# POOL's weight subtractions and scalings, each waiting on a semaphore for the one in front

### What does this kernel compute?

```python
def _smooth_quant_linear(x, w):
    amax_x = jnp.max(jnp.abs(x), axis=0)
    amax_w = jnp.max(jnp.abs(w), axis=0)
    s = jnp.sqrt(jnp.maximum(amax_x, EPS) / jnp.maximum(amax_w, EPS))
    s = jnp.maximum(s, EPS)
    xs = x / s
    ws = w * s
    ...
    return x_q @ w_q.T * x_scale * w_scale.T

def _L0_ffn_ref(x, Wg, Wu, Wd, Wr, temperature):
    ...
    weights = _golden_weights(x, Wr, temperature)
    gate = jnp.einsum('btd,edf->betf', x, Wg)
    up = jnp.einsum('btd,edf->betf', x, Wu)
    h = jax.nn.silu(gate) * up
    e_out = jnp.einsum('betf,efd->betd', h, Wd)
    out = jnp.einsum('bte,betd->btd', weights, e_out)
    return out

x = _layernorm(x + _L0_attn_ref(...), axis=-1)
x = _layernorm(x + _L0_xattn_ref(x, fside_BxS2xS2_0, ctx_1024), axis=-1)
x = _layernorm(x + _L0_ffn_ref(x, ...), axis=-1)
```

### What was edited?

Each of POOL's subtractions now adds one to `w_ready`, and POOL waits for that count before it goes on to the next; so do the four scalings with `w_scaled`. Before, only the last piece of a slice or of a scaling added one, and nothing made one piece wait for the piece in front. All that wait for these semaphores count in pieces now (36 a turn, not 9; 4 a scaling, not 1) and wait for the same pieces as before. The wait for the high part comes once a slice and not once a piece.

```diff
         SPLITS = 2 * KF + 1
+        PIECES = SPLITS * KD
...
-                sp.wait_ge(w_ready, SPLITS * w - 1)
+                sp.wait_ge(w_ready, PIECES * w - KD)
                 for i in range(2):
                     sp.dma_start(raw[i][:], views[i][w % E]).then_inc(w_in[i], 16)
-                sp.wait_ge(w_ready, SPLITS * w)
+                sp.wait_ge(w_ready, PIECES * w)
...
                     if j == 0:
-                        pe.wait_ge(w_ready, SPLITS * w + 2 * f + 2)
+                        pe.wait_ge(w_ready, PIECES * w + 2 * KD * (f + 1))
...
                 if j == 0:
-                    pe.wait_ge(w_ready, SPLITS * (w + 1))
+                    pe.wait_ge(w_ready, PIECES * (w + 1))
...
                     if at == (5 if i else 6):
-                        dve.wait_ge(w_scaled, q + 1)
+                        dve.wait_ge(w_scaled, KD * (q + 1))
...
             def split(w):
 
+                n = PIECES * w
                 for i, (which, cols) in enumerate(split_slices()):
+                    pool.wait_ge(w_hi_ready, SPLITS * w + i + 1)
                     for k in range(KD):
-                        pool.wait_ge(w_hi_ready, SPLITS * w + i + 1)
-                        last = nc.gpsimd.tensor_tensor(w_lo[which][:, k, cols], raw[which][:, k, cols],
-                                                       w_hi[which][:, k, cols].bitcast(F32), ALU.subtract)
-                    last.then_inc(w_ready, 1)
+                        nc.gpsimd.tensor_tensor(w_lo[which][:, k, cols], raw[which][:, k, cols],
+                                                w_hi[which][:, k, cols].bitcast(F32), ALU.subtract).then_inc(w_ready, 1)
+                        n = n + 1
+                        pool.wait_ge(w_ready, n)
 
             def scale_weights(u, i):
...
                 for t in range(KD):
-                    last = nc.gpsimd.tensor_tensor(w[:, t, :], w[:, t, :], w_row[:, 0:width], ALU.mult)
-                last.then_inc(w_scaled, 1)
+                    nc.gpsimd.tensor_tensor(w[:, t, :], w[:, t, :], w_row[:, 0:width], ALU.mult).then_inc(w_scaled, 1)
+                    pool.wait_ge(w_scaled, KD * q + t + 1)
```

### What does the profiler show before the change?

How to read it: one execution, slowest core, us unless ns; L and a number is a source line. 1 busy time by engine, 2 the same in 40 slices (tenths; PEclk the granted TensorE clock), 3 DMA queues, 4 the chain that set the end, 5 groups by cost and what they waited for, 6 DMA issues and landing times.

```text
span 2218.4 us, 27891 instructions
## 1 busy us (share of the span) xinstructions
PE 2049.6 (92%) x10008; PEld 1685.6 (76%) x10016; DVE 1269.7 (57%) x2650; ACT 756.7 (34%) x1661; POOL 511.4 (23%) x756
## 2 busy tenths in 40 slices
PE   7799999999999999644899998999999999999997
PEld 5578888888888888532678776877877888888886
DVE  5577777777777777787555446436455322222224
ACT  4344444444444444333223222222232222212221
POOL 1211221111221112013134033213320333113330
PEclk9899999999999999965899999999999999999999
DMA  5100000000000000210110121011102110011101
GB/s 182 44 13 14 13 13 12 13 12 25 0 25 5 20 0 1 72 42 29 57 57 35 42 67 57 1 57 57 57 1 95 57 57 30 27 57 57 57 0 38
DMA packets 50628, 83.18 MB, mean 37 GB/s; under 512 B 2816, under 2 KB 14976, under 8 KB 50560
## 3 DMA queue, kind: packets, MB, share of 16 engines
q1 hardware_dynamic: 50560, 82.27, 10.8%
HBM read 78.07 MB, written 4.19 MB: 37 GB/s over the span
## 4 chain that ended last, share of the span: by engine, by line
PE 45%; DVE 6%; ACT 1%; issue 1%; DMA 0%; DVEq 0%; SPq 0%
PE down_bank L88 5%; PE down_bank L90 5%; PE down_bank L89 5%; PE gate_bank L88 5%; PE gate_bank L90 5%; PE gate_bank L89 5%; PE up_bank L90 5%; PE up_bank L88 5%; PE up_bank L89 5%; DVE res L1844 1%; DVE route L1764 1%; DVE late_amax L1659 1%; DVE h_lo L1836 1%; DVE res L1689 1%; PE side_bank L1406 1%
## 5 line engine op out<-in xcount | busy, mean ns | idle before, releaser
L1834 DVE TENSOR_TENSOR h<-up_bank,silu 128x512 f32<-128x512 f32 x128 | 88.3, 690 | 350.4 <-ACT silu L1631 350.2
L1889 POOL TENSOR_TENSOR lo_gate<-raw_gate,hi_gate 128x128 fp32r<-128x128 f32 x256 | 110.0, 463 | 731.4 <-ACT hi_gate L1553 731.4
L1631 ACT ACTIVATE silu<-gate_bank 128x512 f32<-128x512 f32 x128 | 76.4, 597 | 534.0 <-PE up_bank L90 533.9
L1844 DVE SCALAR_TENSOR_TENSOR res<-down_bank,weight,res 128x512 f32<-128x512 f32 x128 | 91.4, 748 | 212.6 <-PE down_bank L90 212.6
L88 PE MATMUL gate_bank<-xt_hi,hi_gate 128*128 128x512 f32 x512 | 207.6, 406 | 4.3 <-DVE h L1834 4.3
L88 PE MATMUL down_bank<-hi_down,h_hi 128*128 128x512 f32 x512 | 203.2, 397 | 9.1 <-DVE res L1844 8.9
L90 PE MATMUL gate_bank<-xt_hi,lo_gate 128*128 128x512 f32 x512 | 202.2, 395 | 0.0
L89 PE MATMUL gate_bank<-xt_lo,hi_gate 128*128 128x512 f32 x512 | 202.2, 395 | 0.0
L89 PE MATMUL down_bank<-lo_down,h_hi 128*128 128x512 f32 x512 | 199.8, 390 | 0.0
L90 PE MATMUL down_bank<-hi_down,h_lo 128*128 128x512 f32 x512 | 199.4, 390 | 0.0
L90 PE MATMUL up_bank<-xt_hi,lo_up 128*128 128x512 f32 x512 | 199.2, 389 | 0.0
(11 more groups left out here) (337 smaller groups left out, 4931.8 us busy)
## 6 DMA issues: line engine op xcount, KB each, us to landing
raw_gate<-in_w_g SPq DMA_DIRECT2D x16, 1024.0 KB, 5.3
raw_up<-in_w_u SPq DMA_DIRECT2D x16, 1024.0 KB, 7.5
raw_down<-in_w_d SPq DMA_DIRECT2D x16, 1024.0 KB, 6.7
res<-in_x SPq DMA_DIRECT2D x4, 1024.0 KB, 7.5
raw_o<-in_w_o_t SPq DMA_DIRECT2D x8, 512.0 KB, 3.8
out_y<-res SPq DMA_DIRECT2D x8, 512.0 KB, 5.2
x_t<-in_x_t SPq DMA_DIRECT2D x3, 1024.0 KB, 5.5
raw_q<-in_wq_nope SPq DMA_DIRECT2D x8, 384.0 KB, 3.3
```

The costliest lines, as they stand in the source:

```text
L1631: nc.scalar.activation(silu[:], gate[f % 2][:], ACT.Silu).then_inc(silu_ready, 1)
L1834: nc.vector.tensor_tensor(h[:], up[f % 2][:], silu[:], ALU.mult).then_inc(h_ready, 1)
L1844: nc.vector.scalar_tensor_tensor(row, down[t % 2][:], weight[:, u * QB + t, bass.ds(e, 1)], row, ALU.mult, ALU.add).then_inc(down_added, 1)
L1889: last = nc.gpsimd.tensor_tensor(w_lo[which][:, k, cols], raw[which][:, k, cols], w_hi[which][:, k, cols].bitcast(F32), ALU.subtract)
```

### What were the times without the change?

| | us |
|---|---|
| median of 3 runs | 2211.96 (2206.46 to 2214.19) |
| profiled execution, its own time | 2220.24 |
| span of the profiled execution | 2218.4 |
| PE busy | 2049.6 (92%) |
| DVE busy | 1269.7 (57%) |
| ACT busy | 756.7 (34%) |
| POOL busy | 511.4 (23%) |

### Did it help?

Change in run time: -1.1%.

The changed kernel takes 2189.31 us (median of 4, 2188.83 to 2193.01) beside 2213.07 us for the kernel before (median of 4, 2206.46 to 2222.24): ratio 0.9893, 95% interval 0.9856 to 0.9931. That is 24 us less; 27 were forecast.

What follows compares the result with a forecast made beforehand. TensorE was taken to bound the expert stage, held up by DVE. Gains of 8.7 + 4.3 + 3.3 + 4.8 + 1.5 + 4, about 27 us, gave 2186 us, range 2174 to 2207.

Steps and rivals of the forecast that it cites:

- POOL is far from the path: Expert stage: TensorE bounds it, so longer POOL bursts cost nothing; weights are ready over 5 us before TensorE asks.
- DVE is kept out "until the burst is over": Expert stage: POOL's back-to-back pieces keep out long SBUF-to-SBUF DVE operations, which end just after the burst.
- First stall: TensorE's 9.82 us wait at 1052: it resumes near 1054, not 1062.64, a gain of 8.7 us.
- Second stall: After 1368: the residual add ends some 8.4 us earlier, so TensorE's wait of 4.31 us goes.
- the next wait, 6.37 us for `late_amax`: TensorE's wait after 1368: about 3.3 of 6.37 us go, as DVE's own work still queues there.
- Third stall: TensorE's wait at 1660: about 4.8 of 7.91 us go.
- A shorter hold near 1143: At 1143 in the expert stage: a shorter hold gives perhaps 1.5 us.
- TensorE's clock behind the second and third stall: A dozen or so matmuls there run at a granted clock near half; about 4 us of that go.
- the mechanism: The chain leaves a gap between POOL's pieces; DVE waits for one piece (0.46 us, 1.29 for down), not the burst.

### Why was the prediction right, and where its sum was not?

The cause is shown. In the kernel before, POOL's 36 subtractions of a burst follow each other without a pause, and a DVE operation with two inputs in SBUF, or a tensor_scalar from SBUF to SBUF, that comes up inside a burst mostly does not get in until the burst is over: a residual add of 2.3 us took 11.1 us, a scaling of 128x4 numbers 8.8 us. TensorE, the bound of this stage, then waits for what DVE owes it. The chain makes POOL wait between pieces, DVE gets in after one piece at most, and 24 us go. With the per-piece counting kept and only POOL's waits on itself taken away the kernel took 2211.0 us, ratio 1.0003 to the kernel before, and the add took 11.15 us again. So the waits carry the whole effect, and not the finer counting or the fewer waits for the high part. And where POOL waited for itself only before and after its four down pieces, the add took 6.21 us and the scaling 3.83 us, each let in at POOL's wait. That kernel took 2195.1 us though most of its bursts are longer by only some 0.6 us (19.1 us, beside 18.5 before and 24.0 with the whole chain), so a slower POOL is not what helps either. The waits in the subtractions and those in the scalings of the late weights were not tested apart.

That it is SBUF on which DVE and POOL meet was tested from the other side. With one operand of the router's sum taken from PSUM, and POOL as before, the sum took 0.25 us in the midst of a burst; the next tensor_scalar from SBUF to SBUF took 5.7 us in its place.

On this the Trainium skill, "SBUF — State Buffer", section "Who interferes with whom", says that DVE and GpSimd share one pair of SBUF ports, that a DVE instruction with two SBUF inputs, or a tensor_scalar in a two-port mode, contends for it, and that one with at most one SBUF input outside those modes does not. The traces agree: two-input sums and tensor_scalars were kept out; the sum with a PSUM input (0.25 us) and a reduction of one SBUF tile (3.93 us inside a burst, 3.81 us behind one) were not. The page also has whoever issues first take the pair for the whole instruction while the other blocks. By that DVE would wait for one piece, which the traces put at 1.3 us at most; the measured wait passed 12 pieces and more in a row (8.76 us), so for rows of GpSimd instructions that do not wait for each other the measurement goes beyond the page and decides.

Point by point, with what the prediction said in front. What a place "gave" is what TensorE's timeline gained there between a second profile of the kernel before (2214.18 us) and the one of the changed kernel (2188.83 us); `late_amax`, `late_hidden` and `late_factor` are tiles of the late steps that TensorE transposes.

- "POOL is far from the path", so that longer bursts cost nothing: right. Each piece starts 0.54 us after the one in front and not 0.42, bursts of 36 pieces are 4.7 to 6.5 us longer, and in the expert stage no wait of TensorE on POOL's result appears after the change.
- DVE is kept out "until the burst is over", told of operations "from SBUF to SBUF": right for the operations that it read, too wide as a rule. A reduction from SBUF to SBUF ran inside a burst, as said above. (The router's operation, which the prediction calls a subtraction, is a sum.)
- First stall, TensorE's wait of 9.82 us for the router's sum, put at 8.7 us: this step failed. The wait stood in the one profiled execution of 2220.24 us; in an unchanged execution of 2214.18 us the same sum took 0.19 us and the wait was 0.60 us. There, a later scaling of the router is kept out for 5.71 us, and the place gave 2.5 us. A stall that hangs on which moment DVE meets a burst should have been held against the spread of the times: the profiled execution was 8 us above the median.
- Second stall, the wait of 4.31 us behind the residual add, "go": right, 4.35 us fell to nothing.
- Of the next wait, 6.37 us for `late_amax`, about 3.3 us were to go: this step failed too. That wait grew, from 5.92 to 7.96 us. TensorE, no longer held in front of it, comes to it earlier, and DVE does not bring its result earlier by as much: its norm is a row of small operations, and with a chain about every second one waits for a piece. The row took 6.60 us, and 2.95 us in the kernel before, where it ran after the burst. With POOL's down slice moved behind it the row took 3.66 us and the wait 5.57 us. The two waits together fell from 10.27 to 7.96 us, and the place gave 5.1 us with the clock.
- Third stall, about 4.8 of 7.91 us for the router's sum of the last batch: 7.92 fell to 2.56 us, 5.4 us, of which 0.7 went again later.
- A shorter hold near 1143 (`h_lo`, 2.8 us, in front of the first `late_amax`), "perhaps 1.5 us": TensorE's wait fell from 3.15 to 1.25 us, and the place gave 4.6 us with the clock.
- Two stalls of the same kind were not in the sum: the waits of 2.39 us for `late_hidden` and 2.13 us for `late_factor`, worth 4.2 and 2.6 us. They were in the trace; the prediction summed the four longest waits and the hold near 1143.
- TensorE's clock behind the second and third stall, "about 4 us": too small. The six places with waits gave 24.4 us with 16.4 us less of waiting, so some 8 us by difference, and in the 5 us behind five of these waits the granted clock was higher after the change than before (0.53 and 1.00 at the first `late_amax`). At the first `late_amax` alone 4.6 us were gained with 1.9 us less of waiting.

So the mechanism and the range held. That 27 us came so near to 24 is luck in good part: a term of 8.7 us that an ordinary execution does not have, and one that went the wrong way, stood against two missed stalls and a clock term that was too small.

### What carries over to other kernels?

Where a DVE operation on a few numbers takes microseconds, look whether POOL is in a long row of instructions that do not wait for each other, and whether the operation ends just after that row. A wait of POOL for its own piece in front frees the operation (here two such waits in a burst of 36 gave 2195.1 us, one after every piece 2189.3, none 2211.0, each beside 2210 to 2214 us for the kernel before); a wait whose count another engine has already reached does not: the kernel before has one at every piece. One operand in PSUM frees an operation too, but the next tensor_scalar or two-input operation in SBUF can be kept out in its place, and freeing the router's sum alone gave 2208.2 us beside 2210.2. Chained pieces are not free for DVE: a row of small dependent DVE operations now pays a part of a piece at about every second one, so keep POOL's large pieces away from such rows. A profile is one execution: before summing its stalls, set its own time beside the spread.

### What was not expected of the hardware?

Two things, neither explained by these runs. With POOL waiting for itself once a slice, inside a down slice of four pieces with no such wait between them DVE got in after each piece (1.21, 1.22 and 1.20 us for three small operations, and the same with two waits in a burst: 1.22, 1.22 and 1.20 us); in a row of 32 pieces without a wait eight pieces started before it got in. What decides whether the end of a piece lets DVE in was not tried.

And within an unbroken burst of the kernel before, the router's first sum was let in at once in one execution (0.19 us) and kept out to the end in another (9.41 us). Where the sum came up within a piece differs. It was let in 0.32 us behind the start of a piece, 0.10 us ahead of the next (sum at 1051.29, piece at 1050.97); in the kernel with counts and no waits it was let in at the same place (1050.06, 1049.75). It was kept out 0.09 us behind a start (sum at 1053.17, piece at 1053.08). The other operations that came up among such small pieces of 128x128 and were kept out to the end of the burst did so 0.09 to 0.27 us behind a start, but for one at 0.39 us. That the moment within a piece decides fits these cases, of which only two were let in; no run tested it.
